# Second attention's stacks prepared, and its first products for maxima issued, between the steps behind the last chunk of the first experts

## What was changed

The two clears of the key stacks go to GpSimd between the last two chunks' work, behind the last hidden products. SyncE issues the next experts' weights and the stacks of rounds 0 and 1 ahead of the last chunk's stores. Pairs 0 to 5 of round 0 go behind beside steps 4, 5 and 6 of the last chunk, two each, on PE and on VectorE; `pe_full` and `dve_full` begin at pair 6. VectorE fills the values' stacks ahead of the last chunk's beside steps. The four waits for `stages[1].done` are gone; GpSimd waits for the first values instead. ScalarE runs one small Exp ahead of the first scores. `x_out` moves to the end of its SBUF overlay.

```diff
+    BESIDE_BACK = {4: (0, 1), 5: (2, 3), 6: (4, 5)}
...
-            x_out = osb("x_out", [P, TPC, D])
...
+            x_out = osb("x_out", [P, TPC, D])
...
+        def first_pairs(L):
+
+            return range(1 + max(m for ms in L.BESIDE_BACK.values() for m in ms), L.FIRST)
+
+        def pe_pair_beside_back(pe, L, n):
+
+            for m in L.BESIDE_BACK.get(n, ()):
+                if m == 0:
+                    pe.wait_ge(L.stacks_loaded[0], 16 * L.loads)
+                pe_pair(pe, L, 0, 0, m, m, m % 2)
+
         def pe_full(pe, L):
-            pe.wait_ge(L.stacks_loaded[0], 16 * L.loads)
-            for m in range(L.FIRST):
+            for m in first_pairs(L):
                 pe_pair(pe, L, 0, 0, m, m, m % 2)
...
         def act_full(act, L):
+
+            nc.scalar.activation(e_sm[:, 0, 0:1], mhalf[:, 0:1], ACT.Exp)
...
+        def dve_pair_beside_back(dve, L, n):
+
+            for m in L.BESIDE_BACK.get(n, ()):
+                dve_pair(dve, L, m, m, m % 2)
+
         def dve_full(dve, L):
-            dve_fill_values(dve, L)
-            for m in range(L.FIRST):
+            for m in first_pairs(L):
...
-        def pool_full(pool, L):
+        def pool_clear_full(pool, L):
+
+            pool.wait_ge(stages[1].h_ready, 2 * B * SPC)
             for p in range(2):
                 nc.gpsimd.memset(k_st[p][:, :, :].bitcast(F32), 0.0).then_inc(L.zeroed, 1)
+
+        def pool_full(pool, L):
+            pool.wait_ge(stages[1].v_saved, CPB)
             pool_first_values(pool, L)
...
-        def sp_full(sp, L):
+        def sp_first_full(sp, L):
+
             for p in range(2):
                 sp.wait_ge(L.zeroed, p + 1)
                 sp_load_full(sp, L, p, p)
...
             for n in range(SPC):
                 pe_beside(pe, st, n, 2 * B - 1, None, 0, layer)
+                if layer == 0:
+                    pe_pair_beside_back(pe, layers[1], n)
...
+            if layer == 0:
+                dve.wait_ge(st.hid_ready, 2 * B * SPC)
+                dve_fill_values(dve, layers[1])
             for n in range(SPC):
                 dve_beside(dve, st, n, 2 * B - 1, None, 1, layer)
+                if layer == 0:
+                    dve_pair_beside_back(dve, layers[1], n)
...
             for c in (2 * B - 2, 2 * B - 1):
+                if layer == 0 and c == 2 * B - 1:
+                    pool_clear_full(pool, layers[1])
...
+                if c == 2 * B - 1:
+                    sp.dma_start(w_raw[0][:, :], d["we1"]).then_inc(raw_loaded[0], 16)
+                    sp.dma_start(w_raw[1][:, :], d["we2"].rearrange("p n c -> p (n c)")).then_inc(raw_loaded[1], 16)
+                    sp_first_full(sp, layers[1])
                 store_chunk(c, c // 2, c % 2)
...
-            pool.wait_ge(stages[1].done, 2 * B + 1)
...
-            act.wait_ge(stages[1].done, 2 * B + 1)
...
-            dve.wait_ge(stages[1].done, 2 * B + 1)
...
-            pe.wait_ge(stages[1].done, 2 * B + 1)
```

More of the change, by code:

```diff
@@ L890, in sp_full @@
                 sp_load_full(sp, L, p, p)
+        def sp_full(sp, L):
             sp_load_aug(sp, L, 0, 0, 0)
@@ L1514, in _ @@
                     sp_load_o(sp, st, layers[0], f, f // 2, f % 2)
-            sp.dma_start(w_raw[0][:, :], d["we1"]).then_inc(raw_loaded[0], 16)
-            sp.dma_start(w_raw[1][:, :], d["we2"].rearrange("p n c -> p (n c)")).then_inc(raw_loaded[1], 16)
             sp_full(sp, layers[1])
```

## The computation

```python
x = _layernorm(x + _L0_attn_ref(x, ...))   # causal, scores clipped to -10..10
x = _layernorm(x + _L0_ffn_ref(x, ...))    # 8 experts, top 2, silu(h1) * h2
x = _layernorm(x + _L1_attn_ref(x, ...))   # full, rotary, softmax with row maximum
x = _layernorm(x + _L1_ffn_ref(x, ...))    # 4 experts, top 2, exact gelu

# _L1_attn_ref
q, k, v = (t.reshape(B, S, H, hd).transpose(0, 2, 1, 3) for t in (q, k, v))
q, k = _apply_rope(q, cos_emb, sin_emb), _apply_rope(k, cos_emb, sin_emb)
scores = jnp.einsum('bhqd,bhkd->bhqk', q, k) / jnp.sqrt(hd)
attn = jax.nn.softmax(scores, axis=-1)
out = jnp.einsum('bhqk,bhkd->bhqd', attn, v)
```

## Where the time went without the edit

| | |
|---|---|
| Time, median of 3 runs | 1823.97 us (1819.42 to 2005.59) |
| The profiled execution's own time | 1815.96 us |
| Its span | 1814.1 us |
| PE busy | 1639.9 us (90%) |
| DVE (VectorE) busy | 1443.9 us (80%) |
| ACT (ScalarE) busy | 1212.4 us (67%) |
| POOL (GpSimd) busy | 108.0 us (6%) |
| Chain that ended last | PE 70%, DVE 12%, issue 8%, ACT 5% |
| PE busy, 780 to 795 us | 0 us |
| Granted TensorE clock, 765 to 840 us | 0.50 in most stretches of it |

### Profiler output for the unedited kernel

The page is one execution under the profiler, slowest core; times in us unless marked ns, Lnnn a source line. Parts: engine busy times, 40 slices in busy tenths (PEclk is TensorE's granted clock), DMA queues, the critical chain, the costliest instruction groups (busy, mean ns, idle before and its releaser), DMA issues.

```text
span 1814.1 us, 33594 instructions
## 1 busy us (share of the span) xinstructions
PE 1639.9 (90%) x11168; PEld 841.6 (46%) x11168; DVE 1443.9 (80%) x2519; ACT 1212.4 (67%) x1842; POOL 108.0 (6%) x187
## 2 busy tenths in 40 slices
PE   5889999699999999838999999999999996888787
PEld 3333333365655565413444444444444434656565
DVE  3789999767777777548999999999999936778777
ACT  3889999534344444205888888888888885666565
POOL 1000000001110101020000000000000000000100
PEclk9899999899999999957999999999999997999999
DMA  7572332101110111130111111111111110000000
GB/s 224 147 221 82 94 93 87 44 14 48 49 35 20 40 48 35 35 123 8 35 37 35 46 45 41 35 35 35 35 41 35 36 33 27 20 20 19 20 24 12
DMA packets 63717, 95.92 MB, mean 53 GB/s; under 512 B 22512, under 2 KB 31600, under 8 KB 62976
## 3 DMA queue, kind: packets, MB, share of 16 engines
q1 hardware_dynamic: 63616, 94.56, 17.1%
HBM read 51.01 MB, written 43.52 MB: 52 GB/s over the span
## 4 chain that ended last, share of the span: by engine, by line
PE 70%; DVE 12%; issue 8%; ACT 5%; SPq 2%; DMA 1%; POOL 1%; DVEq 0%; ACTq 0%; POOLq 0%
PE full_o L716 14%; PE hid_pair L989 11%; PE max_pair L687 11%; PE score L701 7%; PE causal_o L448 5%; PE bank L1078 5%; PE triple L432 5%; DVE negmax_h L789 2%; PE bank L1019 2%; PE bank L998 2%; PE bank L1090 1%; ACT cprobs L476 1%; ACT o_sb L765 1%; PE hid_pair L921 1%; PE bank L1044 1%
## 5 line engine op out<-in xcount | busy, mean ns | idle before, releaser
L789 DVE TENSOR_REDUCE negmax_h<-max_pair 128x2 f32<-128x1024 f32 x512 | 620.7, 1222 | 48.7 <-PE max_pair L687 47.3
L757 ACT ACTIVATE probs<-score 128x512 f32<-128x512 f32 x1024 | 556.0, 597 | 92.9 <-PE score L701 45.4
L716 PE MATMUL full_o<-probs,v_st 128*32 128x256 f32 x4096 | 327.2, 392 | 16.3 <-ACT o_sb L765 16.3
L687 PE MATMUL max_pair<-k_st,q_st 64*128 64x512 f32 x1024 | 264.0, 512 | 30.5 <-DMA q_st<-q_scr 20.9
L476 ACT ACTIVATE cprobs<-triple 128x1536 f32<-128x1536 f32 x192 | 265.5, 1454 | 20.7 <-PE triple L432 17.9
L701 PE MATMUL score<-q_st,k_st 64*128 64x512 f32 x1024 | 224.2, 405 | 1.6 <-ACT probs L757 1.6
L687 PEld LDWEIGHTS max_pair<-k_st,q_st 64*128 64x128 f32 x1024 | 98.6, 189 | 243.8 <-issue 207.2
L989 PE MATMUL hid_pair<-x_hi,w_hi 128*128 128x512 f32 x384 | 181.1, 472 | 6.7 <-ACT act_s L1189 6.7
L1184 ACT ACTIVATE act_s<-hid_pair 128x512 f32<-128x512 f32 x128 | 76.4, 597 | 160.2 <-PE hid_pair L989 160.1
L506 DVE TENSOR_SCALAR cprobs<-cprobs 128x1536 f32<-128x1536 f32 (+6 forms) x272 | 163.7, 626 | 0.4 <-ACT cprobs L476 0.4
L716 PEld LDWEIGHTS full_o<-probs,v_st 128*32 128x32 f32 x4096 | 82.0, 108 | 168.6 <-issue 86.5
(11 more groups left out here) (135 smaller groups left out, 1688.8 us busy)
## 6 DMA issues: line engine op xcount, KB each, us to landing
o_scr<-o_sb SPq DMA_DIRECT2D x64, 256.0 KB, 2.1
k_st<-k_scr SPq DMA_DIRECT2D x64, 128.0 KB, 2.8
q_st<-q_scr SPq DMA_DIRECT2D x128, 64.0 KB, 2.4
q_st<-q_scr SPq DMA_DIRECT2D x16, 512.0 KB
k_st<-k_scr SPq DMA_DIRECT2D x64, 104.0 KB
q_scr<-qk_hi SPq DMA_DIRECT2D x24, 256.0 KB, 2.9
k_scr<-qk_hi SPq DMA_DIRECT2D x24, 256.0 KB, 3.2
q_scr<-qk_lo SPq DMA_DIRECT2D x16, 256.0 KB, 3.0
```

The costliest lines, as they stand in the source:

```text
L687: last = nc.tensor.matmul(ring[slot][:, k, :], q_st[p][rows, qt * P:(qt + 1) * P], k_st[p][rows, j, half * CH:(half + 1) * CH], start=True ...
L716: last = nc.tensor.matmul(full_o[SLOT * j:SLOT * (j + 1), cols], v_st[p][:, kt, j, :], probs[s % NP][:, j, cols], start=(kt == 0 and part ...
L757: nc.scalar.activation(probs[s % NP][:, L.HEADS[j], :], sbank[L.score_bank(e)][:, :], ACT.Exp, scale=SCALE).then_inc(L.exp_done, 1)
L789: nc.vector.tensor_reduce(negmax_h[:, qt // TPC, half, heads[0]:heads[1] + 1:2, qt % TPC], ring[slot][:, :, :], AXX, ALU.max, negate=True) ...
```

## A guess before measuring

It took a serial chain on a half-empty core as the bound, with VectorE's reductions the limit behind it. Reductions ending 22.5 us earlier plus 1.3 for the table load made 24 us; it predicted 1798 us, range 1788 to 1809.

## Timing with the edit

Change in run time: -1.7%.

| | before | after |
|---|---|---|
| Time, median | 1824.99 us (4 runs, 1819.42 to 2005.59) | 1793.84 us (4 runs, 1790.57 to 1796.66) |
| Ratio | | 0.9834, 95% interval 0.9805 to 0.9864 |
| Span of the profiled execution | 1814.1 us | 1794.0 us |
| PE busy | 1639.9 us (90%) | 1642.9 us (92%) |
| DVE busy | 1443.9 us (80%) | 1443.7 us (80%) |

The kernel is 1.7% faster, some 31 us between the medians. The highest run of before, 2005.59 us, was a disturbed one: the ratio leaves it out, and the median without it is 1823.97 us. The engines do the same work, and the gain is idle time that went away at the joint of the two stages. The joint is measured in the traces as the stretch from the start of VectorE's last hidden product of the first experts to the start of ScalarE's first Exp of the second attention; it is 28.36 us shorter (75.83 - 47.47).

The account below looks back on a forecast made before the run.

Parts of the forecast that it names:

- The time: Whole kernel: 1798 us, range 1788 to 1809, an improvement of 1.4%; chance of 0.91 for within 2%.
- Stores, clears and loads leave the path: Between last chunk and second attention: the change takes the stores, the clears and the loads off the serial path.
- The clears push GpSimd's norm step back by 0.7 us: GpSimd, last chunk: clearing takes about 7 us from 756 and pushes its 762.62 step back by some 0.7 us.
- Stack 0 lands near 767 us, as TensorE wants it: Last chunk: the first early-loaded key stack should land near 767 us, close to when TensorE wants it.
- 22 reductions and the turn take 26 us: VectorE, start of second attention: 22 reductions take 25 us and the turn 1 us, ending near 810; before, 832.5.
- The early table load gives 1.3 us: ScalarE, ahead of the first scores: moving its 1.28 us table load early adds 1.3 us to the gain.
- The chunk's last VectorE work comes at 784 us instead of 780.7: VectorE, end of last chunk: its last work comes at 784 instead of 780.7 us, with six reductions done.
- I count nothing for the clock: TensorE, at the joint: it stays at the half clock (0.50) as before and VectorE sets the pace, so no gain counted.
- The strongest rival forecast: Second attention's start: half clock outlasts it by some thirty half steps, each about 0.9 us longer, giving 1826 us; no separate chance.

Follow-up runs that it names:

- the four other kernels: The change with stacks early alone (1807.64 us), without pairs beside (1804.78), with TensorE's products only beside, results dropped (1803.03), or with the four store waits put back (1803.81).

## Looking back

### Why the prediction was right, and where it missed

The measured cause: the joint, from VectorE's last hidden product of the first experts to the first Exp of the second attention, shrank from 75.8 to 47.5 us. Before the change the second attention could not start until the last chunk's stores had landed, the key stacks were cleared and the stacks loaded, 18.83 us behind the stores' issue, and then had 28 reductions of 1.14 us in front of its first scores. The change takes both apart. Preparing stacks, fill and table early, alone, shortened the joint by 12.5 us; no longer waiting for the stores by a further 8.0 us; six pairs of products and reductions in the gaps of the last chunk by a further 7.8 us. Together that is 28.4 us in the traces; the medians are 31 us apart, and what the difference is made of is not resolved.

- **The time.** 1798 us was forecast with 1788 to 1809, and the median is 1793.84. The sum behind it was a gain of 23.8 us (22.5 for the reductions that end earlier, 1.3 for the table load), called 24; off 1824 us that gives 1800, so the forecast stands 2 us below its own sum. The joint gave 28.4, 4.6 us more than the sum.
- **Stores, clears and loads leave the path.** Right. With the four waits for the stores put back and all else kept, the joint grew from 47.5 to 54.9 us; with the pairs taken out as well, it was 63.3 us, against 75.8 before.
- **The clears push GpSimd's norm step back by 0.7 us.** Right in size: 0.58 us (6.16 us behind the last hidden product, where it was 5.58).
- **Stack 0 lands near 767 us, as TensorE wants it.** Right: the first pair ran at 766.14 after a wait of 0.16 us.
- **22 reductions and the turn take 26 us from the chunk's last VectorE work, on a half clock that costs nothing there.** Nearly: they ran from 779.12 to 804.39 (791.90 + 12.49), 25.3 us, with the clock at 0.50 and VectorE busy for 9.96 of 10 us over 785 to 795.
- **The early table load gives 1.3 us.** Right by the traces of before and after: the first Exp stood 0.41 us behind the last reduction before (832.87 - 832.46), and stands 0.89 us ahead of it now (803.50 against 804.39), 1.30 us.
- **The chunk's last VectorE work comes at 784 us instead of 780.7.** This term was mis-sized. The pairs were charged to the chunk's own steps, 3.3 us in all with the clears, of which 1.2 us for the first four products ahead of the query products; counted from the last hidden product the query products came 1.21 us later than before (11.26 against 10.05), 0.58 of it from the clears and the other 0.63 from those four. Measured from the last hidden product, the stores' issue came 0.48 us earlier than before (23.19 against 23.67), not 3.3 us later: 3.8 us of the 4.6 us missed. Most of the rest is the 0.7 us by which the 22 reductions and the turn were overrated.
- **"I count nothing for the clock."** That is the step behind it. It holds where VectorE sets the pace, in the run of reductions. In the last chunk's tail VectorE waited for TensorE's products, and there the forecast gave no price to a clock that rises earlier. With the twelve products in the gaps, the granted clock rose to 1.00 at 770 us, with TensorE busy through 767 to 771 us; before, it rose at 776 us (14 against 19 us behind the last hidden product). The key products then took 1.96 us instead of 3.75, the query products 3.06 instead of 3.78. When TensorE alone issued those products and VectorE reduced none, the stores' issue moved from 24.25 to 22.24 us behind the last hidden product: 2.0 us from the clock, net of the products' own time. Three traces with products in the gaps had key products of 1.95 to 1.96 us, three without had 3.54 to 3.75. VectorE's six reductions, of 1.17 us each, then added only 0.95 us to the tail (23.19 against 22.24), and 0.21 us in the trace with the four waits put back (22.45). Before the change VectorE was idle there for 5.09 and 3.94 us at a time, waiting for the query and key products.
- The Trainium skill, "TensorE: Matmul & The Clock Gate", Part 1 on the HAM clock gate, says that the array's clock is gated by how busy the engine has lately been, with 1.2 GHz as the resting state. The granted clock here agrees: it fell from 1.00 to 0.50 between 762 and 763 us, inside a stretch of 5.62 us in which TensorE sat idle, and stood at 1.00 from 770 us, when products had filled TensorE since 767.
- **The strongest rival forecast**, that the half clock would last some thirty half steps into the second attention and eat the gain (1826 us), did not come true. The clock was 0.61 over 810 to 815 us and 1.00 from 815, which puts its return near 814, some 10 us behind the first Exp (803.50); before, it was 0.50 up to 840 us and 0.96 over 840 to 850, some 8 us behind the first Exp (832.87). From the first Exp to the end of the attention the two took 663.4 and 662.1 us; the four other kernels took 662.6 to 664.5, so the 1.3 us between them is no more than traces of like kernels differ.

### What to carry to other kernels

A barrier between stages is worth asking apart: what does the next stage's first step truly need? Here clears and loads needed only the last hidden product, and the stores' landing was needed by nobody for the first rounds; the two, with a table load moved early, were worth 20.5 us of a joint of 76. Where the tail of a stage leaves one engine idle between dependent steps, the next stage's independent work fits in it almost free, and on TensorE it can shorten the tail itself, by bringing the clock to 1.00 earlier. Count an inserted step by the gap that it fills, not by its own duration.

### What the hardware showed that was not expected

- More work made the tail shorter: twelve products added on TensorE, results unused, and the chunk's stores were issued 2.0 us earlier, with the granted clock at 1.00 about 14 us behind VectorE's last hidden product instead of 20.
- TensorE stayed at 0.50 through the whole run of reductions although it was 70% busy (7.00 of 10 us over 785 to 795, with VectorE at 9.96 of 10). It rose near 814 us, when scores and values had filled it since 805. Stretch table of after (us, busy us and instructions of PE, PEld, DVE, ACT, POOL, then PEclk, DMA share, GB/s):

```profile
805.00:810.00 5.00, 5.00 (x20) 2.33 (x19) 1.50 (x2) 3.64 (x8) 0.00 (x0) 0.50 0.00 0
810.00:815.00 5.00, 5.00 (x36) 1.82 (x36) 3.13 (x3) 2.90 (x6) 0.00 (x0) 0.61 0.01 3
815.00:820.00 5.00, 5.00 (x50) 2.25 (x50) 4.95 (x7) 4.39 (x9) 0.42 (x2) 1.00 0.02 3
```

  VectorE was the limit up to the first scores, so the half clock could cost nothing there; behind them TensorE is full (5.00 of 5), and it could.
- The table load took 1.28 us and the Exp behind it started 0.02 us later (777.16 + 1.28 = 778.44, then 778.46); it began 0.01 us behind the copy ahead of it, and moving it gave 1.30 us. The Trainium skill, "ScalarE: Activation LUTs", What ACT_TABLE_LOAD costs, has the same 1283 ns for the load and adds a drain of about 1380 ns to each switch. This trace agrees with the first and shows no such drain; by its figure the move would have been worth an estimated 2.66 us, and the measurement decides.
- Whether the dips of the clock in the last experts (0.93 and 0.97 after, 1.00 in the same stretches before) have to do with the change stays open. They lay far from what the change touches. From the weight casts to the end, the profiled executions of the three kernels that still wait for the last stores took 319.1 us: before, the four waits put back (1794.0 - 1474.91), and those waits put back without the pairs (1808.4 - 1489.29). The three that don't wait took 327.1 us (the change), 326.3 (without the pairs beside, 1799.2 - 1472.89) and 324.5 (TensorE's products alone beside, 1802.2 - 1477.72). So the split follows the waits and not the pairs. It is one execution of each, and no run tests a cause. The medians don't settle it: taking the waits away gained 2.9 us without the pairs (1807.64 to 1804.78), less than the 8.0 of the joint, and 10.0 us with them (1803.81 to 1793.84), more than its 7.5.
- Executions of one kernel differ along with the clock: over 18 runs of the kernel before, the quickest (1812.38 us) had a mean granted clock of 0.963 and the slowest (1831.24 us) 0.951; no run shows which of the two follows the other. That spread of 19 us is why parts of 2 to 8 us are read here from the joint in the traces and not from the medians.
